# Attention loop of a four-layer block: the output step of a group stands ahead of the next pair's score reduction on VectorE

## The chip, the cores and the metric

The kernel runs on one core of a Trainium2 chip. The metric is the device time of one execution in microseconds. The kernel before took 2648.08 us (median of 3 runs, 2647.8 to 2650.65). The engines are called as the profile calls them: PE (TensorE: matmuls, and PEld for its weight loads), DVE (VectorE), ACT (ScalarE), POOL (GpSimd) and SP (SyncE, which issues most DMAs here).

## The reference, cut to what matters

Four layers are applied to x of 4 x 512 x 256. Each adds to x the output of a feed-forward part, fed by a "cond" part. In layers 0, 1 and 3 the cond part is an attention with 16 heads of 64, one shared key and value head, and one extra "null" key; layer 2 and the feed-forward parts are expert mixtures and a ternary linear map. The change lies in the attention alone:

```
x = x + _L0_ffn_ref(_L0_cond_ref(x, ...), L0_ffn_weight)      # attention, ternary linear
x = x + _L1_ffn_ref(_L1_cond_ref(x, ...), ...)                # attention, experts
x = x + _L2_ffn_ref(_L2_cond_ref(x, ...), ...)                # experts, experts
x = x + _L3_ffn_ref(_L3_cond_ref(x, ...), ...)                # attention, experts

# the attention (layers 1 and 3; layer 0 has a given bias and no l2norm)
sim = jnp.einsum('bhid,bjd->bhij', q, k) * SCALE + attn_bias
sim = jnp.where(causal, neg, sim)
sim = jnp.where(m, sim, neg)
attn = jax.nn.softmax(sim, axis=-1)
out = jnp.einsum('bhij,bjd->bhid', attn, v)
return ln(out.transpose(0, 2, 1, 3).reshape(b, n, HEADS * DIM_HEAD) @ Wout, g_out)
```

## The kernel before

The function `attention` is called three times, for layers 0, 1 and 3. Its unit of work is a **step** p: one pair of heads i (8 pairs), one block of 128 queries q (4 blocks) and one batch row b (4 rows), 128 steps in all. Since the mask is causal, block q has 128 x (q+1) keys, so a step is 128, 256, 384 or 512 keys wide. The blocks go in the order 0, 3, 1, 2 (`ORDER`), and the four steps that share i and q are a **group** G, of which there are 32 to a call. A group is named below by its width.

The order of the work is written out by hand, engine by engine, as a software pipeline over p. Nothing reorders it. In one iteration:

- **PE** (L905 to L913) does `scores(p + 2)`, then `turn(p - 1)`, in the third iteration of a group `turn_sums`, then `values(p - 4)`. `scores` fills one PSUM bank for each of the two heads, first the mask of both (L860), then keys times queries of both (L864). There are three such banks, `s_ps`, used in turn, so the first mask matmul of a step needs the banks of the step two before to have been read, and the second needs the first half of the step just before it to have been read (`s_read`, L859). `turn` transposes the probabilities through a PSUM tile `t_ps` (L876). `values` multiplies them with v into `o_ps` (L899), a single tile with a place for each of the group's four steps; the first `values` of the next group waits until the tile has been read (`out_ready`, L896).
- **DVE** (L797 to L805) does `largest(p + 1)`: for each head it adds the bias to the scores and keeps the largest of them (L774, which frees the score bank). In the first iteration of a group it does `put_out(p // B - 2)`: it multiplies `o_ps` by the reciprocal sums and stores the result (L793). It waits there for the last `values` of that group (`pv_done`). For every second step it copies the transposed probabilities out of PSUM (`take_pt`, L782), for steps of 128 keys always, and once in a group it takes reciprocals (`invert`, L786).
- **ACT** does the exponentials of step p (L818), the other `take_pt` copies (L830) and once in a group `take_rb` (L837), the copy of the reciprocal sums that `put_out` reads.
- **POOL** makes the sums and spreads the reciprocals (L747 to L755), and in layer 0 masks the diagonal of the bias (L737). **SP** loads the bias of a pair of heads two pairs ahead.

With p = 4G + 8, `put_out(G)` waits for `values(4G + 3)`, which PE does at the end of its iteration 4G + 7, and `largest(p + 1)` works on the scores 4G + 9, which PE makes at the start of that same iteration. The next thing on PE is `scores(4G + 10)`. This place, where the group G + 2 is being scored, is called a **boundary** below, and named by the width of the group G + 2.

Of the kernel before, what the change touches and what calls it, by code (L numbers as in the profile page):

```python
# [21 lines left out]
B, S, D = 4, 512, 256  # L22
# [630 lines left out]
def attention(nc, c, l, bias_of, causal_select):  # L653
# [6 lines left out]
    with ExitStack() as stack:  # L660
# [23 lines left out]
        def bias_ap(i, q, hh):  # L684

            return bias[i % 2][hh][:, P * (QT - 1 - q):S] if cosine else bias[i % 2][hh][q][:]

        def turn_of(p):

            return p + max(0, (p - 2) // B)  # L690

        def turn_of_sums(G):

            return min((B + 1) * G + B + 2, NP + G)
# [5 lines left out]
        def pt_and_turned(p):  # L700

            blocks = 2 * (steps[p][1] + 1)
            return pt[p % 4][:, 0:P * blocks].rearrange("p (c n s) -> p c n s", n=2, s=DH), turned_tile(turn_of(p), blocks)

        def group_ap(tile, G):

            i, q, _ = steps[B * G]
            return tile[:, :, q, 2 * i:2 * i + 2]

        def taken_by_vector(p):  # L710

            return steps[p][1] == 0 or p % 2 == 1

        @block.sync
        def _(sp):
            if cosine:
                sp.wait_ge(c.bands_stored, 32)
            for i in range(HP):
                if i >= 2:
                    sp.wait_ge(s_read, 2 * ROUND * (i - 1))  # L720
                if cosine:
                    for hh in range(2):
                        sp.dma_start(bias[i % 2][hh][:], bias_of(i, hh)).then_inc(bias_loaded[i % 2][0], 16)
                else:
                    for q in ORDER:
                        for hh in range(2):
                            sp.dma_start(bias[i % 2][hh][q][:], bias_of(i, hh, q)).then_inc(bias_loaded[i % 2][q], 16)
# [30 lines left out]
        @block.vector  # L758
        def _(dve):
            def largest(p):  # L760
                i, q, b = steps[p]
                n = P * (q + 1)
                if p % B == 0:
                    if causal_select:
                        dve.wait_ge(bias_ready, 2 * (p // B + 1))
                    elif p % ROUND == 0:
                        dve.wait_ge(bias_loaded[i % 2][0], 32 * (i // 2 + 1))
                for hh in range(2):
                    h = 2 * i + hh
                    dve.wait_ge(s_ready, 2 * p + hh + 1)  # L770
                    if p >= 4:
                        dve.wait_ge(p_ready, 2 * (p - 4) + hh + 1)

                    nc.vector.tensor_tensor_reduce(sc[p % 4][:, hh, 0:n], s_ps[(2 * p + hh) % 3][:, 0:n], bias_ap(i, q, hh), -1.0, c.nsn[:, b, q, h:h + 1],  # L774
                                                   ALU.add, ALU.min, nmax[:, b, q, h:h + 1]).then_inc(s_read, 1)

            def take_pt(p):
                e = turn_of(p)
                dve.wait_ge(turned, 2 * (e + 1))
                if p >= 4:  # L780
                    dve.wait_ge(pv_done, p - 3)
                nc.vector.tensor_copy(*pt_and_turned(p)).then_inc(t_copied[e % 2], 1)  # L782

            def invert(G):
                dve.wait_ge(sum_ready, G + 1)
                nc.vector.reciprocal(group_ap(rinv, G), group_ap(rsum, G)).then_inc(rinv_ready, 1)  # L786

            def put_out(G):
                i, q, _ = steps[B * G]
                e = turn_of_sums(G)  # L790
                dve.wait_ge(t_copied[e % 2], e // 2 + 1)
                dve.wait_ge(pv_done, B * (G + 1))
                nc.vector.tensor_tensor(c.out_t[:, i, :].rearrange("p (b q s) -> p b q s", b=B, q=QT)[:, :, q, :],  # L793
                                        o_ps[:], rb_sb[:], ALU.mult).then_inc(out_ready, 1)

            largest(0)
            for p in range(NP + B + 1):  # L797
                if p + 1 < NP:
                    largest(p + 1)
                if p % B == 0 and p > B:  # L800
                    put_out(p // B - 2)
                if 2 <= p < NP + 2 and taken_by_vector(p - 2):
                    take_pt(p - 2)
                if p % B == 1 and p > B:
                    invert(p // B - 1)  # L805
            dve.wait_ge(out_ready, NG)
# [43 lines left out]
        def _(pe):  # L850
# [40 lines left out]
            def values(p):  # L891
                _, q, b = steps[p]
                e = turn_of(p)
                pe.wait_ge(t_copied[e % 2], e // 2 + 1)
                if p % B == 0 and p:
                    pe.wait_ge(out_ready, p // B)  # L896
                for kb in range(q + 1):
                    for hh in range(2):
                        last = nc.tensor.matmul(o_ps[DH * hh:DH * (hh + 1), p % B, :], c.v[:, QT * b + kb, :],  # L899
                                                pt[p % 4][:, P * ((q + 1) * hh + kb):P * ((q + 1) * hh + kb + 1)], start=(kb == 0), stop=(kb == q))  # L900
                last.then_inc(pv_done, 1)
# [1103 lines left out]
```

## Time and profile before

| | |
|---|---|
| time, median of 3 runs | 2648.08 us (2647.8 to 2650.65) |
| the profiled execution | 2648.08 us, span 2646.1 us |
| PE busy | 2088.9 us (79%), mean granted clock 0.886 |
| DVE busy | 1094.4 us (41%) |
| ACT busy | 954.9 us (36%) |
| POOL busy | 674.2 us (25%) |
| L774 on DVE (`largest`) | 390.6 us in 768 instructions |
| L818 on ACT (exponentials) | 422.2 us in 768 |
| L899 on PE (`values`) | 293.2 us in 3840 |

The three attention loops run from about 143 to 404 us, 637 to 895 us and 1910 to 2172 us. In the picture of 40 slices (66 us each) they are where PE, DVE and ACT are all high: PE 9, DVE and ACT 8. The last us column of a group of the page is idle time of the engine just before the group, with what ended it. Durations of matmuls are of single instructions that overlap, since PE is a pipeline; a group's duration on the timeline is from its first start to its last end.

### The profile page before, as it was taken

The numbers are of one execution on the slowest core, as the hardware profiler recorded it, in microseconds if no ns is written. First come the engines' busy times: TensorE is split into PE (matmuls) and PEld (weight loads), VectorE is DVE, ScalarE is ACT, GpSimd is POOL, SyncE is SP. The second block draws the span as 40 slices with busy tenths as digits, with TensorE's granted clock in tenths as the row PEclk, the third lists the DMA queues.
The fourth block names the chain that finished last, engine by engine and source line by source line (L and its number), as shares of the span: only waits on it lengthen the run. The fifth ranks groups of instructions, "written<-read, shape, count | busy, mean of one in ns | idle before, by whom it ended". The sixth has DMA issues, their size and how long they took to land. (4 is left out here: it accounts for less than half of the span.)

```text
span 2646.1 us, 46415 instructions
## 1 busy us (share of the span) xinstructions
PE 2088.9 (79%) x16286; PEld 1476.9 (56%) x16287; DVE 1094.4 (41%) x3083; ACT 954.9 (36%) x2531; POOL 674.2 (25%) x1062
## 2 busy tenths in 40 slices
PE   2989998797999883799758833966799989459990
PEld 2557775554777563476545623853477766326660
DVE  5368882355888421000043321116478861211112
ACT  0268880055878300112112310113578760012220
POOL 2012121275111024200144253026711111230005
PEclk8999999998999995899858965988899999679995
DMA  2021106000000002223212341430000000611113
GB/s 80 8 61 42 42 22 221 20 1 17 18 18 18 19 0 98 69 95 130 75 57 82 107 145 48 159 129 8 16 18 18 18 20 1 215 66 46 46 36 102
DMA packets 105965, 158.31 MB, mean 60 GB/s; under 512 B 14586, under 2 KB 74896, under 8 KB 105772
## 3 DMA queue, kind: packets, MB, share of 16 engines
q1 hardware_dynamic: 89196, 112.77, 13.3%
q0 software_dynamic: 16576, 42.99, 4.8%
q8 instruction: 119, 1.95, 0.3%
q14 instruction: 74, 0.61, 0.1%
HBM read 120.53 MB, written 47.27 MB: 63 GB/s over the span
## 5 line engine op out<-in xcount | busy, mean ns | idle before, releaser
L818 ACT ACTIVATE att_pr<-all_h,att_nmax 128x128 f32<-128x128 f32 (+3 forms) x768 | 422.2, 552 | 93.2 <-DVE att_nmax L774 92.0
L774 DVE CUSTOM_DVE_ANT_0 all_h<-att_s_ps,att_bias,mem_nsn 128x128 f32<-128x128 f32 (+3 forms) x768 | 390.6, 546 | 136.0 <-PE att_s_ps L864 77.3
L899 PE MATMUL att_o_ps<-att_pt,mem_v 128*64 128x128 f32 x3840 | 293.2, 282 | 4.4 <-DVE mem_qt L793 1.5
L864 PE MATMUL att_s_ps<-mem_kt,mem_qt 64*128 64x512 f32 (+3 forms) x1536 | 290.8, 449 | 0.0
L876 PEld LDWEIGHTS att_t_ps<-all_ident,att_pr 64*128 64x128 f32 x3840 | 183.4, 139 | 107.9 <-issue 43.3
L899 PEld LDWEIGHTS att_o_ps<-att_pt,mem_v 128*64 128x64 f32 x3840 | 203.2, 136 | 31.7 <-issue 7.0
L876 PE MATMUL att_t_ps<-all_ident,att_pr 64*128 64x64 f32 x3840 | 188.3, 223 | 11.0 <-DVE att_pt L782 10.1
L754 POOL COPY att_rexp<-att_rinv 128x512 f32<-128x512 f32 x96 | 58.6, 610 | 514.5 <-DVE att_rinv L786 514.5
L1019 PE MATMUL out_y_ps<-out_wo,mem_qt 128*128 128x256 f32 x768 | 178.3, 385 | 8.9 <-ACT out_pn_t L967 8.9
L782 DVE COPY att_pt<-att_t_ps 128x256 f32<-128x256 f32 (+3 forms) x240 | 177.4, 739 | 1.0 <-PE att_t_ps L876 1.0
L1466 PE MATMUL exp_f_h_ps<-exp_f_xs_t,cw_f_w 128*128 128x512 f32 (+1 forms) x512 | 171.7, 494 | 1.5 <-DVE exp_f_xs_t L1503 1.5
L1478 PE MATMUL exp_f_y_ps<-cw_f_w,exp_f_hid 128*128 128x256 f32 x768 | 168.4, 379 | 0.0
L1019 PEld LDWEIGHTS out_y_ps<-out_wo,mem_qt 128*128 128x128 f32 x768 | 141.9, 190 | 41.5 <-issue 18.1
L1478 PEld LDWEIGHTS exp_f_y_ps<-cw_f_w,exp_f_hid 128*128 128x128 f32 x768 | 144.8, 190 | 19.5 <-issue 0.5
L860 PE MATMUL att_s_ps<-mem_kmask,all_ones_b 64*128 64x128 bf16 (+3 forms) x768 | 136.7, 312 | 24.0 <-DVE att_nmax L774 16.7
L1530 ACT ACTIVATE exp_f_hid<-exp_f_h_ps 128x512 f32<-128x512 f32 (+1 forms) x128 | 62.4, 490 | 243.0 <-PE exp_f_h_ps L1466 243.0
L818 ACT ACTIVATION_READ_ACCUMULATOR att_pr<-all_h,att_nmax 128x1 f32 x768 | 145.3, 189 | 0.0
L864 PEld LDWEIGHTS att_s_ps<-mem_kt,mem_qt 64*128 64x128 f32 x1536 | 136.8, 196 | 1.6
L1466 PEld LDWEIGHTS exp_f_h_ps<-exp_f_xs_t,cw_f_w 128*128 128x128 f32 x512 | 99.2, 194 | 68.3 <-issue 60.9
L830 ACT ACTIVATE att_pt<-att_t_ps 128x1024 f32<-128x1024 f32 (+1 forms) x144 | 116.7, 810 | 31.6 <-PE att_t_ps L876 31.6
L591 PE MATMUL in_q_ps<-in_wq,all_xt 128*128 128x512 f32 x256 | 119.5, 612 | 2.8 <-ACT all_xt L490 2.8
L1692 DVE COPY til_f_xs_t<-til_f_x_ps 128x256 f32<-128x256 f32 x40 | 17.0, 425 | 226.7 <-PE til_f_x_ps L1616 226.7
(310 smaller groups left out, 3091.1 us busy)
## 6 DMA issues: line engine op xcount, KB each, us to landing
cw_f_w<-in_L_ffn_w_dram SPq DMA_DIRECT2D x16, 1024.0 KB, 8.8
cw_f_w<-in_L_ffn_W_dram SPq DMA_DIRECT2D x16, 1024.0 KB, 8.3
band<-rev SPq DMA_DIRECT2D x2, 4096.0 KB, 27.0
att_bias<-band SPq DMA_DIRECT2D x32, 256.0 KB, 3.0
til_c_xs<-sorted SPq DMA_DIRECT2D x40, 128.0 KB, 2.1
expert<-til_c_ys POOLq DMA_DIRECT2D x40, 128.0 KB, 2.0
til_f_xs<-sorted SPq DMA_DIRECT2D x40, 128.0 KB, 2.0
expert<-til_f_ys POOLq DMA_DIRECT2D x40, 128.0 KB, 2.0
```

What stands on the lines that cost most here:

```text
L591: last = nc.tensor.matmul(q_ps[t % 2][:, n, :], c.xt[:, k, P * t:P * (t + 1)], wq[:, k, S * n:S * (n + 1)], start=(k == 0), stop=(k == KD ...
L774: nc.vector.tensor_tensor_reduce(sc[p % 4][:, hh, 0:n], s_ps[(2 * p + hh) % 3][:, 0:n], bias_ap(i, q, hh), -1.0, c.nsn[:, b, q, h:h + 1], ...
L782: nc.vector.tensor_copy(*pt_and_turned(p)).then_inc(t_copied[e % 2], 1)
L818: nc.scalar.activation(pr[p % 4][:, hh, 0:n], sc[p % 4][:, hh, 0:n], ACT.Exp, scale=-1.0, bias=nmax[:, b, q, h:h + 1], accum_out=rsum[:, b ...
L830: nc.scalar.activation(*pt_and_turned(p), ACT.Copy).then_inc(t_copied[e % 2], 1)
L860: nc.tensor.matmul(s_ps[k % 3][:, 0:n], c.ones_b[d, :], c.kmask[d, b, 0:n], start=True, stop=False)
L864: nc.tensor.matmul(s_ps[k % 3][:, 0:n], c.qt[d, i, tok], c.kt[d, b, 0:n], start=False, stop=True).then_inc(s_ready, 1)
L876: last = nc.tensor.transpose(t_ps[e % 2][:, n, (q + 1) * hh + kb, :], pr[p % 4][d, hh, P * kb:P * (kb + 1)], c.ident[d, d])
L899: last = nc.tensor.matmul(o_ps[DH * hh:DH * (hh + 1), p % B, :], c.v[:, QT * b + kb, :], pt[p % 4][:, P * ((q + 1) * hh + kb):P * ((q + 1) ...
L1019: nc.tensor.matmul(y_ps[b % 2][:, q, :], c.out_t[:, p, S * b + P * q:S * b + P * (q + 1)], wo[:, p, :], start=(p == 0), stop=False)
L1466: last = nc.tensor.matmul(h_ps[f % 4][:, 0:cap], w1_sb[n][:, k, P * f:P * (f + 1)], xs_t[n][:, k, :], start=(k == 0), stop=(k == KD - 1))
L1478: last = nc.tensor.matmul(y_ps[(YT * n + t // 2) % 2][:, t % 2, :], hid[n][:, f, P * t:P * (t + 1)], w2_sb[n][:, f, :], start=(f == 0), st ...
```

## The change

On DVE the two pieces `put_out` and `largest(p + 1)` change places in the iterations in which both stand. Nothing else is touched.

```diff
             largest(0)
             for p in range(NP + B + 1):
+                if p % B == 0 and p > B:
+                    put_out(p // B - 2)
                 if p + 1 < NP:
                     largest(p + 1)
-                if p % B == 0 and p > B:
-                    put_out(p // B - 2)
                 if 2 <= p < NP + 2 and taken_by_vector(p - 2):
                     take_pt(p - 2)
```

The order of PE, ACT, POOL and SP is the same row for row. On DVE, at a boundary of 384 keys in layer 0, before (each L774 comes with a row that reads out its result; `s_ps2`, `s_ps0` are the banks of the two heads, `rb_sb` the reciprocal sums):

```order
L782 COPY att0_pt1<-att0_t_ps0 128x512
L774 ISA all_h,att0_nmax<-att0_s_ps2,att0_bias002,mem0_nsn 128x384
L774 ISA att0_nmax 128x1
L774 ISA all_h,att0_nmax<-att0_s_ps0,att0_bias012,mem0_nsn 128x384
L774 ISA att0_nmax 128x1
L793 TENSOR_TENSOR mem0_qt<-att0_o_ps,att0_rb_sb 128x4x128
L774 ISA all_h,att0_nmax<-att0_s_ps1,att0_bias002,mem0_nsn 128x384
```

The same place of the changed kernel:

```order
L782 COPY att0_pt1<-att0_t_ps0 128x512
L793 TENSOR_TENSOR mem0_qt<-att0_o_ps,att0_rb_sb 128x4x128
L774 ISA all_h,att0_nmax<-att0_s_ps2,att0_bias002,mem0_nsn 128x384
L774 ISA att0_nmax 128x1
L774 ISA all_h,att0_nmax<-att0_s_ps0,att0_bias012,mem0_nsn 128x384
L774 ISA att0_nmax 128x1
L774 ISA all_h,att0_nmax<-att0_s_ps1,att0_bias002,mem0_nsn 128x384
```

L793 moved ahead of the four rows of one step, and stands right behind the copy L782. At a boundary of 512 keys, before, where a copy follows L793:

```order
L782 COPY att0_pt1<-att0_t_ps0 128x256
L774 ISA all_h,att0_nmax<-att0_s_ps0,att0_bias103,mem0_nsn 128x512
L774 ISA att0_nmax 128x1
L774 ISA all_h,att0_nmax<-att0_s_ps1,att0_bias113,mem0_nsn 128x512
L774 ISA att0_nmax 128x1
L793 TENSOR_TENSOR mem0_qt<-att0_o_ps,att0_rb_sb 128x4x128
L782 COPY att0_pt2<-att0_t_ps0 128x256
L774 ISA all_h,att0_nmax<-att0_s_ps2,att0_bias103,mem0_nsn 128x512
```

And in the changed kernel:

```order
L782 COPY att0_pt1<-att0_t_ps0 128x256
L793 TENSOR_TENSOR mem0_qt<-att0_o_ps,att0_rb_sb 128x4x128
L774 ISA all_h,att0_nmax<-att0_s_ps0,att0_bias103,mem0_nsn 128x512
L774 ISA att0_nmax 128x1
L774 ISA all_h,att0_nmax<-att0_s_ps1,att0_bias113,mem0_nsn 128x512
L774 ISA att0_nmax 128x1
L782 COPY att0_pt2<-att0_t_ps0 128x256
L774 ISA all_h,att0_nmax<-att0_s_ps2,att0_bias103,mem0_nsn 128x512
```

Here too one row moved past the four rows of one step; the copy stays behind them.

## Rows read from the trace of the kernel before

**Rows 1.** Windows: stretch, its us, busy us (instructions) by engine, PE clock, DMA share.

```profile
638.00:897.00 259.00, 248.92 (x3577) 181.82 (x3577) 205.49 (x656) 202.02 (x624) 37.78 (x129) 0.98 0.05 15
1960.00:2090.00 130.00, 126.79 (x1868) 92.58 (x1866) 106.22 (x341) 105.15 (x325) 19.19 (x66) 1.00 0.06 19
...
550.00:580.00 30.00, 26.27 (x115) 15.55 (x114) 18.30 (x27) 18.26 (x23) 26.85 (x27) 1.00 0.01 1
```

**Rows 2.** Waits of the whole program: who for whom, us, times, longest.

```profile
DVE mem_qt L793 <- PE att_o_ps L899: 41.9, 75, 2.9
...
PEld att_s_ps L860 <- DVE att_nmax L774: 62.6, 216, 5.1
...
PEld att_t_ps L876 <- DVE att_pt L782: 33.0, 69, 0.9
```

**Rows 3.** The page's group of the `values` matmuls; last is idle time before them.

```profile
L899 PE MATMUL att_o_ps<-att_pt,mem_v 128*64 128x128 f32 x3840 | 293.2, 282 | 4.4 <-DVE mem_qt L793 1.5
```

**Rows 4.** Timeline, 384-key boundary, layer 3: start us, us, engine, line.

```profile
2065.25 0.62 DVE L774 CUSTOM_DVE_ANT_0 all_h<-att_s_ps,att_bias,mem_nsn 128x384 f32<-128x384 f32 x1 [0.66 <-PE att_s_ps L864]
...
2065.38 1.09 PE L899 MATMUL att_o_ps<-att_pt,mem_v 128*64 128x128 f32 x16
...
2065.79 0.08 DVE L774 DVE_READ_ACCUMULATOR2_ANT att_nmax<- 128x1 f32 x1
...
2066.41 0.34 PE L860 MATMUL att_s_ps<-mem_kmask,all_ones_b 64*128 64x384 bf16 x2
...
2066.59 0.69 DVE L793 TENSOR_TENSOR mem_qt<-att_o_ps,att_rb_sb 128x512 f32<-128x512 f32 x1 [0.18 <-PE att_o_ps L899]
```

**Rows 5.** Timeline, 128-key boundary, layer 3.

```profile
2072.73 0.66 PE L899 MATMUL att_o_ps<-att_pt,mem_v 128*64 128x128 f32 x8
...
2073.32 0.23 PE L860 MATMUL att_s_ps<-mem_kmask,all_ones_b 64*128 64x128 bf16 x2
...
2073.51 0.69 DVE L793 TENSOR_TENSOR mem_qt<-att_o_ps,att_rb_sb 128x512 f32<-128x512 f32 x1 [0.67 <-PE att_o_ps L899]
...
2074.11 0.34 DVE L774 CUSTOM_DVE_ANT_0 all_h<-att_s_ps,att_bias,mem_nsn 128x128 f32<-128x128 f32 x1
...
2074.38 0.08 DVE L774 DVE_READ_ACCUMULATOR2_ANT att_nmax<- 128x1 f32 x1
```

**Rows 6.** Timeline, 256-key boundary, layer 3.

```profile
2088.76 0.44 PE L899 MATMUL att_o_ps<-att_pt,mem_v 128*64 128x128 f32 x4
...
2089.13 0.28 PE L860 MATMUL att_s_ps<-mem_kmask,all_ones_b 64*128 64x256 bf16 x2
...
2089.31 0.69 DVE L793 TENSOR_TENSOR mem_qt<-att_o_ps,att_rb_sb 128x512 f32<-128x512 f32 x1 [0.45 <-PE att_o_ps L899]
...
2090.32 0.08 DVE L774 DVE_READ_ACCUMULATOR2_ANT att_nmax<- 128x1 f32 x1
```

**Rows 7.** Timeline, 512-key boundary, layer 3.

```profile
2080.15 0.75 DVE L774 CUSTOM_DVE_ANT_0 all_h<-att_s_ps,att_bias,mem_nsn 128x512 f32<-128x512 f32 x1 [0.58 <-PE att_s_ps L864]
...
2080.16 0.88 PE L899 MATMUL att_o_ps<-att_pt,mem_v 128*64 128x128 f32 x12
...
2080.97 0.39 PE L860 MATMUL att_s_ps<-mem_kmask,all_ones_b 64*128 64x512 bf16 x2
...
2082.05 0.28 PE L876 MATMUL att_t_ps<-all_ident,att_pr 64*128 64x64 f32 x4
...
2082.43 0.74 DVE L774 CUSTOM_DVE_ANT_0 all_h<-att_s_ps,att_bias,mem_nsn 128x512 f32<-128x512 f32 x1
...
2083.10 0.08 DVE L774 DVE_READ_ACCUMULATOR2_ANT att_nmax<- 128x1 f32 x1
...
2083.24 0.39 PE L860 MATMUL att_s_ps<-mem_kmask,all_ones_b 64*128 64x512 bf16 x1
...
2084.20 0.77 PE L876 MATMUL att_t_ps<-all_ident,att_pr 64*128 64x64 f32 x16
...
2084.40 0.75 DVE L774 CUSTOM_DVE_ANT_0 all_h<-att_s_ps,att_bias,mem_nsn 128x512 f32<-128x512 f32 x1
```

## The prediction, made before the changed kernel was run

> **What bounds the kernel now.** I read the page first for the share of the engines, then windows over one of the three attention loops, then the waits, and last the timeline around single boundaries. One attention loop takes 259 us in the second call, and PE is busy for 248.9 of them; in an inner stretch of it, 130 us of the third call, for 126.8, or 97.5%, at full clock, while DVE is at 82% and ACT at 81% [rows 1]. So a loop runs at the pace of PE. The waits agree. The 216 waits of PE's weight loads for a freed score bank sum to 62.6 us, 0.29 us each [rows 2], and many of these are the 0.17 us that a satisfied wait shows as well. DVE on the other hand has time to spare, and spends part of it at `put_out`: it waited 75 times of 96, 41.9 us in all, for `values` [rows 2]. That is the wait to look at, for it ends with the last `values` of a group, the piece that stands last in PE's iteration. At 384 keys: `values` starts at 2065.38 and lasts 1.09, so ends at 2066.47; `put_out` starts at 2066.59, 0.12 later; PE's next `scores` started at 2066.41 and waits for nothing [rows 4].
>
> **The change, part by part.** There are 128/4 = 32 groups in a call. `put_out` and `largest(p + 1)` stand in one iteration for p = 8, 12, ... 124, so 30 times a call and 90 times in all; the last two `put_out` of a call have no `largest` beside them and stay where they are. No instruction, DMA or semaphore is added or removed. What moves is one DVE instruction of 0.69 us, and with it its wait.
>
> Before, `largest` of the step 4G + 9 ran while PE did `turn` and `values`, and `put_out` then ran while PE did the next `scores` and `turn`. Both were covered. Now `put_out` stands first and holds DVE until `values` has ended. Queued behind it are the two halves of `largest(4G + 9)`, and for the first of them PE waits: the second mask matmul of `scores(4G + 10)` writes the bank that this half reads. PE can issue one mask matmul, and then stands until `put_out` and half a `largest` have gone by. Only the copies of DVE and the exponentials of ACT for step 4G + 9 stand behind as well, and PE wants those one or two iterations later, by when it is itself late by the same amount.
>
> The price of a boundary is the new start of the second mask matmul less the old start of the first, less 0.1 us, since one mask matmul is already done when PE waits. That 0.1 is from a place where PE waited this way: from the mask matmul that had waited, 2083.24, to the next `turn`, 2084.20, is 0.96, against 2082.05 - 2080.97 = 1.08 where neither waited; I round to 0.1 for all widths. From the end of the read-out of `largest` to the mask matmul is 0.06 (2083.10 + 0.08 = 2083.18, then 2083.24) [rows 7]. From the start of `put_out` to the next instruction of DVE is 0.60 (2073.51 to 2074.11) [rows 5].
>
> - 384 keys, 24 times. `put_out` starts where it started, 2066.59, since it already waited. `largest` starts at 2067.19, its read-out comes 0.54 later (2065.25 to 2065.79) and takes 0.08: 2067.81. PE goes on at 2067.87, against 2066.41: 1.46, less 0.1 is 1.36 us [rows 4].
> - 128 keys, 21 times. The next `largest` behind `put_out` was of the same width before, so its read-out, 2074.38 + 0.08 = 2074.46, is what the moved one will show. 2074.52 - 2073.32 - 0.1 = 1.10 us [rows 5].
> - 256 keys, 24 times. In the same way 2090.32 + 0.08 + 0.06 = 2090.46, less 2089.13 and 0.1: 1.23 us [rows 6].
> - 512 keys, 21 times. Here `put_out` did not wait, for the two halves of `largest` take until after `values`. Now it can start 0.12 after `values`, at 2080.16 + 0.88 + 0.12 = 2081.16. `largest` starts at 2081.76, is read out 0.67 later (2082.43 to 2083.10): 2082.51, and PE goes on at 2082.57. In this stretch DVE is behind, and PE already waited at the next `scores`, so part comes back. The next `largest` starts at best 1.16 behind a mask matmul that waited (2083.24 to 2084.40), at 2083.73 against 2082.43: a shift of 1.30 us, which everything behind it keeps [rows 7].
>
> The sum: 24 x 1.36 = 32.6, 21 x 1.10 = 23.1, 24 x 1.23 = 29.5 and 21 x 1.30 = 27.3, together 112.5 us. The rows are of layer 3; the loops of the other two layers do the same steps at the same pace, and the select of layer 0's bias on POOL is not on the changed path. The profiled execution took 2648.1 us, 2.0 beside its span of 2646.1, and is the median of the runs, so I add to it: 2648.1 + 112.5 = 2761 us (4.2% slower).
>
> What is gained on the other side: `o_ps` is read earlier in relation to `scores`, so the first `values` of the next group never waits for it. It waited for 1.5 us in the whole program [rows 3], which is the whole of that gain and lies within the rounding.
>
> The bounds. At the least PE loses the step of `put_out`, 0.60 a boundary, if all of `largest` fitted into places where PE waits already: 90 x 0.60 = 54 us. At the most the whole row of `put_out` and both halves of `largest` count: 0.12 + 0.60 and twice 0.27, 0.40, 0.54 and 0.67 by width (the two middle ones and the last as above, 0.27 from 2074.11 to 2074.38, 0.40 as an estimate between 0.27 and 0.54), on average 0.72 + 2 x 0.47 = 1.66, or 149 us [rows 4, 5, 7]. I take the four worked values, because each is the chain of one boundary read off its own rows.
>
> **The rivals.**
>
> 1. *The other waits of PE take part of it back.* After a stall DVE and ACT have caught up, so PE may no longer wait for the copies (33.0 us of its weight loads) and for the score banks (62.6 us) [rows 2]. If half of these 95.6 us went, the loss would be 112.5 - 48 = 65 us, time 2713. Against it: DVE ends the same list of work about as late behind PE as before, since what stalls PE is DVE, and in the 512-key stretch I have counted it.
> 2. *The lateness of DVE spreads.* Exponentials start late, `turn` waits for them, and the whole bound of 149 us is paid: 2797. For it speaks that ACT is 81% busy and can't make up fast. Against it, `turn` of step 4G + 9 comes two iterations after its scores are read.
> 3. *The clock of PE falls.* PE's granted clock is 1.00 (2.4 GHz) in the inner stretch where PE is 97.5% busy, and the stalls would bring it to about 97.5/1.145, 85% (259 us becoming 259 + 37.5). But between 550 and 580 us PE was busy 26.27 of 30 us, 88%, in shorter and longer gaps, and the clock stayed at 1.00 [rows 1]. If the loops fell to 0.90, their PE work of some 3 x 248.9 = 747 us would take a ninth more, 83 us, time 2844. The Trainium skill, "TensorE: Matmul & The Clock Gate", section "A second HAM failure mode: psum-queue depth-cycling", says that frequent short idle times between groups of matmuls, from cycling through PSUM banks, can make the clock swing between its two levels; this kernel will have just such stalls. By that rule this rival would hold, and by the trace it has little for it.
> 4. *The early `put_out` is free or better (the other side).* The mechanism: the third score bank lets PE run on past the boundary, and the tile `o_ps` is freed sooner, which saves the 1.5 us of rows 3: 2646.6 us. It would decide if `put_out` began at least one step and one half `largest`, 0.60 + 0.27 + 0.14 = 1.0 us, before PE comes to the second mask matmul. The trace has it the other way round: `put_out` begins 0.18 after the first [rows 4, 5, 6], since both follow the same `values`. That is so on 75 of 96 occasions [rows 2]; at the rest DVE is the late one, and the new order makes it later.
>
> **How the numbers follow.** The forecast 2761 has 0.70, rival 1 has 0.11, rival 2 0.11, rival 3 0.05 and rival 4 0.03. The forecast's own range is 2740 to 2785 (0.25 us a boundary either way). Taking in rival 1 in part and rival 2 to near its end gives 2715 to 2797. A difference under 0.2%, 5 us, is about what a measurement of this kernel cannot tell from none: rival 4 falls there for most of its chance. So slower has 0.97, same 0.02, faster 0.01.
>
> **What the changed profile would show.** DVE's wait at L793 for L899 grows from 41.9 us to about 150: before, DVE was free at 2065.25 - 0.66 = 2064.59 and `put_out` began at 2066.59, so 2.0 us at 384 keys [rows 4], and 2080.15 - 0.58 = 2079.57 to 2081.16, 1.6 us, at 512 [rows 7], somewhat less at the others. PE's waits at L860 for L774 grow by about as much as the time does, 90 of them over 1 us, each ending 0.06 behind a read-out. In those places one L860 stands alone, then the gap, then the second, as at 512 keys now. L899's own wait for L793 goes to nothing. Each loop grows by 37 us and nothing outside the three loops does. If the gaps at L860 are there but shorter than 1 us, or the waits for L782 shrink by tens of us, it is rival 1; if waits of L876 for L818 appear, rival 2; if PEclk in the loops is under 0.95, rival 3. The prediction is wrong in its first step if `put_out` begins earlier than 0.1 us behind the end of `values`, or if PE doesn't wait at the second mask matmul.

## The result, and the profile after

The changed kernel takes 2781.43 us (median of 4 runs, 2777.18 to 2785.35) against 2649.36 us before (median of 4, 2647.8 to 2655.44): a ratio of 1.0493, 95% interval 1.047 to 1.0516. It is slower by 132 us, where 2761, slower by 112.5, was forecast. The profiled execution took 2783.28 us with a span of 2781.3, 135.2 more than the span of before. What is read from a trace below, here and in the experiments, is of one execution of each kernel.

From the page of the changed kernel, three of the costliest groups (busy us, mean ns, then the engine's idle time before them and what ended it):

```profile
L774 DVE CUSTOM_DVE_ANT_0 all_h<-att_s_ps,att_bias,mem_nsn 128x128 f32<-128x128 f32 (+3 forms) x768 | 391.9, 548 | 155.3 <-PE att_s_ps L864 100.5
...
L899 PE MATMUL att_o_ps<-att_pt,mem_v 128*64 128x128 f32 x3840 | 302.7, 289 | 1.3 <-DVE mem_qt L793 1.3
...
L860 PE MATMUL att_s_ps<-mem_kmask,all_ones_b 64*128 64x128 bf16 (+3 forms) x768 | 163.4, 313 | 119.0 <-DVE att_nmax L774 114.8
```

The `largest` instructions cost what they did. The `values` matmuls, 293.2 us before [rows 3], take 302.7 us: their mean went from 282 to 289 ns although nothing about them was changed. It is the first sign of what the forecast missed. Their own wait for L793 was 1.5 us and is 1.3, and PE's whole idle time before them 4.4 us and is 1.3.

The waits of the changed kernel (who for whom, total us, times, longest):

```profile
PEld att_s_ps L860 <- DVE att_nmax L774: 167.7, 261, 5.1
...
DVE mem_qt L793 <- PE att_o_ps L899: 151.4, 96, 2.9
PE att_s_ps L860 <- DVE att_nmax L774: 114.8, 105, 4.8
...
PEld att_t_ps L876 <- DVE att_pt L782: 33.0, 69, 0.9
...
PEld att_t_ps L876 <- ACT att_pr L818: 5.5, 29, 0.4
```

`put_out` waited 41.9 us before and waits 151.4 now (about 150 was forecast). PE's weight loads waited 62.6 us for score banks and wait 167.7 [rows 2], 105 more, where an increase about as large as that of the time was forecast: the first mask matmul of each boundary runs inside the stall, and part of the added time, as the next views show, is no wait. Of the 90 waits of PE at the second mask matmul, the 21 at 128 keys last 0.97 us, just under the 1 us that was forecast for all. The wait for the copies L782 stayed at 33.0 us, 69 times, to the digit [rows 2].

The timeline of the changed kernel at the same kind of boundary as rows 4, 384 keys in layer 3 (start us, us, engine, line):

```profile
2143.82 1.09 PE L899 MATMUL att_o_ps<-att_pt,mem_v 128*64 128x128 f32 x16
...
2144.85 0.33 PE L860 MATMUL att_s_ps<-mem_kmask,all_ones_b 64*128 64x384 bf16 x1
2145.04 0.69 DVE L793 TENSOR_TENSOR mem_qt<-att_o_ps,att_rb_sb 128x512 f32<-128x512 f32 x1 [2.01 <-PE att_o_ps L899]
2145.64 0.61 DVE L774 CUSTOM_DVE_ANT_0 all_h<-att_s_ps,att_bias,mem_nsn 128x384 f32<-128x384 f32 x1
2146.18 0.08 DVE L774 DVE_READ_ACCUMULATOR2_ANT att_nmax<- 128x1 f32 x1
...
2146.32 0.33 PE L860 MATMUL att_s_ps<-mem_kmask,all_ones_b 64*128 64x384 bf16 x1 [1.13 <-DVE att_nmax L774]
```

Each link is where it was forecast: `values` ends at 2144.91, `put_out` begins 0.13 later, after a wait of 2.01 us; `largest` follows 0.60 later, its read-out ends 0.62 later, at 2146.26; PE's second mask matmul starts 0.06 behind it. The first started at 2144.85, so the two are 1.47 us apart; the forecast had 1.46.

The loops can be measured from the first to the last L793 of each: 240.3, 239.7 and 239.5 us before, 286.3, 281.1 and 285.6 us in the changed kernel. They grew by 46.1, 41.5 and 46.1 us, 133.7 together, which is all but 1.5 us of the 135.2; 37.5 each was forecast. The intervals from one L793 to the next show where. Two of them, each between two rows, on the timeline of DVE in the changed kernel:

```profile
2058.92 0.69 DVE L793 TENSOR_TENSOR mem_qt<-att_o_ps,att_rb_sb 128x512 f32<-128x512 f32 x1 [1.26 <-PE att_o_ps L899]
...
2070.46 0.69 DVE L793 TENSOR_TENSOR mem_qt<-att_o_ps,att_rb_sb 128x512 f32<-128x512 f32 x1 [2.01 <-PE att_o_ps L899]
...
2135.01 0.69 DVE L793 TENSOR_TENSOR mem_qt<-att_o_ps,att_rb_sb 128x512 f32<-128x512 f32 x1 [1.25 <-PE att_o_ps L899]
...
2145.04 0.69 DVE L793 TENSOR_TENSOR mem_qt<-att_o_ps,att_rb_sb 128x512 f32<-128x512 f32 x1 [2.01 <-PE att_o_ps L899]
```

Both pairs run from a 256-key boundary to a 384-key one, the same work. One takes 11.54 us, the other 10.03. In all three loops there are 24 such intervals, 12 of the short kind, and 12 that are 1.5 us longer; within a loop every other kind of interval repeats to 0.03 us, but for the last one behind a 384-key boundary, which is 0.5 us shorter in both kernels. Windows over the first of the two pairs, the changed kernel (stretch, its us, busy us by engine, then PEclk, DMA share, GB/s):

```profile
2055.00:2058.00 3.00, 2.63 (x48) 1.89 (x48) 2.47 (x7) 3.00 (x9) 0.41 (x2) 1.00 0.00 0
2058.00:2061.00 3.00, 1.95 (x33) 1.45 (x30) 1.69 (x6) 2.48 (x9) 0.00 (x0) 0.94 0.02 5
2061.00:2062.00 1.00, 1.00 (x17) 0.88 (x16) 1.00 (x5) 0.81 (x5) 0.00 (x0) 0.50 0.08 16
2062.00:2063.00 1.00, 1.00 (x14) 1.00 (x12) 1.00 (x2) 0.43 (x2) 0.00 (x0) 0.50 0.03 8
2063.00:2064.00 1.00, 1.00 (x10) 0.67 (x8) 0.03 (x1) 0.00 (x0) 0.77 (x2) 0.50 0.00 0
2064.00:2065.00 1.00, 1.00 (x18) 0.79 (x18) 0.50 (x3) 0.22 (x1) 0.00 (x0) 0.97 0.00 0
```

PE stood still for 1.05 us of 2058 to 2061, and from 2061 to 2064 it was granted 0.50, that is 1.2 GHz, and then 2.4 GHz again. The timeline shows the stall and the same matmuls at both levels (PE, changed kernel):

```profile
2060.07 0.28 PE L860 MATMUL att_s_ps<-mem_kmask,all_ones_b 64*128 64x256 bf16 x1 [1.05 <-DVE att_nmax L774]
...
2061.58 1.97 PE L899 MATMUL att_o_ps<-att_pt,mem_v 128*64 128x128 f32 x16
...
2064.64 1.09 PE L899 MATMUL att_o_ps<-att_pt,mem_v 128*64 128x128 f32 x16
```

Sixteen `values` take 1.97 us in one place and 1.09 in the other. So at this point there was a theory with two parts: the boundaries cost what the chain says, and the rest, 12 x 1.5 = 18 us, is the clock's. The rivals were that the boundaries were priced too low throughout, and that DVE's lateness spreads.

### The profile page after: what moved, and what is told of

Read it like the earlier page. It is cut to its first block and busy times, and to the rows that moved or that the text cites. A ratio compares the mean times of both kernels' runs of the same rounds, so it can differ in the third digit from the quotient of the medians.

```text
span 2781.3 us, 46415 instructions
## 1 busy us (share of the span) xinstructions
PE 2132.1 (77%) x16286; PEld 1509.2 (54%) x16287; DVE 1099.3 (40%) x3083; ACT 965.5 (35%) x2531; POOL 674.8 (24%) x1062
## 5 line engine op out<-in xcount | busy, mean ns | idle before, releaser
L818 ACT ACTIVATE att_pr<-all_h,att_nmax 128x128 f32<-128x128 f32 (+3 forms) x768 | 423.4, 553 | 190.2 <-DVE att_nmax L774 189.0
L774 DVE CUSTOM_DVE_ANT_0 all_h<-att_s_ps,att_bias,mem_nsn 128x128 f32<-128x128 f32 (+3 forms) x768 | 391.9, 548 | 155.3 <-PE att_s_ps L864 100.5
L864 PE MATMUL att_s_ps<-mem_kt,mem_qt 64*128 64x512 f32 (+3 forms) x1536 | 308.3, 461 | 0.0
L899 PE MATMUL att_o_ps<-att_pt,mem_v 128*64 128x128 f32 x3840 | 302.7, 289 | 1.3 <-DVE mem_qt L793 1.3
L860 PE MATMUL att_s_ps<-mem_kmask,all_ones_b 64*128 64x128 bf16 (+3 forms) x768 | 163.4, 313 | 119.0 <-DVE att_nmax L774 114.8
L876 PEld LDWEIGHTS att_t_ps<-all_ident,att_pr 64*128 64x128 f32 x3840 | 197.5, 143 | 101.0 <-issue 35.1
L899 PEld LDWEIGHTS att_o_ps<-att_pt,mem_v 128*64 128x64 f32 x3840 | 210.4, 140 | 27.6 <-issue 1.6
L876 PE MATMUL att_t_ps<-all_ident,att_pr 64*128 64x64 f32 x3840 | 197.7, 228 | 11.1 <-DVE att_pt L782 10.1
L782 DVE COPY att_pt<-att_t_ps 128x256 f32<-128x256 f32 (+3 forms) x240 | 177.7, 740 | 1.0 <-PE att_t_ps L876 1.0
L860 PEld LDWEIGHTS att_s_ps<-mem_kmask,all_ones_b 64*128 64x128 bf16 x768 | 49.7, 94 | 214.1 <-DVE att_nmax L774 167.7
L1019 PEld LDWEIGHTS out_y_ps<-out_wo,mem_qt 128*128 128x128 f32 x768 | 141.9, 190 | 41.5 <-issue 18.1
L818 ACT ACTIVATION_READ_ACCUMULATOR att_pr<-all_h,att_nmax 128x1 f32 x768 | 144.7, 188 | 0.0
L793 DVE TENSOR_TENSOR mem_qt<-att_o_ps,att_rb_sb 128x512 f32<-128x512 f32 x96 | 66.4, 692 | 151.4 <-PE att_o_ps L899 151.4
```

The lines of the kernel that those rows point to most:

```text
L818: nc.scalar.activation(pr[p % 4][:, hh, 0:n], sc[p % 4][:, hh, 0:n], ACT.Exp, scale=-1.0, bias=nmax[:, b, q, h:h + 1], accum_out=rsum[:, b ...
L860: nc.tensor.matmul(s_ps[k % 3][:, 0:n], c.ones_b[d, :], c.kmask[d, b, 0:n], start=True, stop=False)
L864: nc.tensor.matmul(s_ps[k % 3][:, 0:n], c.qt[d, i, tok], c.kt[d, b, 0:n], start=False, stop=True).then_inc(s_ready, 1)
L876: last = nc.tensor.transpose(t_ps[e % 2][:, n, (q + 1) * hh + kb, :], pr[p % 4][d, hh, P * kb:P * (kb + 1)], c.ident[d, d])
L1019: nc.tensor.matmul(y_ps[b % 2][:, q, :], c.out_t[:, p, S * b + P * q:S * b + P * (q + 1)], wo[:, p, :], start=(p == 0), stop=False)
```

## Experiments

**One width at a time.** Four kernels put `put_out` first only where the new group has one width. The edit, for 128 keys (`== 1`, `== 2`, `== 3` for the others):

```diff
             for p in range(NP + B + 1):
+                first = p < NP and steps[p][1] == 0
+                if first and p % B == 0 and p > B:
+                    put_out(p // B - 2)
                 if p + 1 < NP:
                     largest(p + 1)
-                if p % B == 0 and p > B:
+                if not first and p % B == 0 and p > B:
                     put_out(p // B - 2)
```

> put_out goes ahead of largest at the 21 boundaries of 128 keys only. Chain theory (each boundary costs PE the wait for the values, the output step and half a largest; the trace of the changed kernel gives 0.98 us for this width, the prediction said 1.10): +21 to +23 us, and no fall of PE's clock inside the loops. Rival (the whole excess of 133 over 112 us lies in under-priced boundaries, so each width costs 19% over its term): +27 us. Rival (a single kind of boundary is absorbed by PE's other waits): under +10 us.

> Only the 24 boundaries of 256 keys are changed. Chain theory: 1.33 us each from the changed kernel's trace (predicted 1.23), +30 to +32 us, with no falls of the clock or hardly any, since PE stands still once in a cycle of four groups. Under-priced boundaries: +35 us. If the falls of the clock come from this stall alone (all twelve were right behind one of 256 keys): some +45 us and PEclk under 1.00 behind it.

> Only the 24 boundaries of 384 keys are changed. Chain theory: 1.47 us each from the changed kernel's trace (predicted 1.36), +33 to +35 us and clock 1.00. Under-priced boundaries: +39 us.

> Only the 21 boundaries of 512 keys are changed. Chain theory: 1.32 us each (predicted 1.30, with part given back by the wait PE has there already), +27 to +28 us, clock 1.00. Under-priced boundaries: +32 us. The sum of the four runs of this kind: 112 to 116 us if the clock makes the rest, 133 if the boundaries do.

Measured, as ratio to the kernel before with its interval, and by the growth of the three loops in the trace (first to last L793, as above; the last column is the prediction's price):

| keys | ratio | interval | loops grew | boundaries | us each | forecast |
|---|---|---|---|---|---|---|
| 128 | 1.0097 | 1.0076 to 1.0118 | 20.6 us | 21 | 0.98 | 1.10 |
| 256 | 1.0182 | 1.0162 to 1.0203 | 51.8 us | 24 | 1.33 in 11, 2.85 in 13 | 1.23 |
| 384 | 1.0143 | 1.0122 to 1.0165 | 35.1 us | 24 | 1.46 | 1.36 |
| 512 | 1.0117 | 1.0096 to 1.0138 | 27.5 us | 21 | 1.31 | 1.30 |

The medians of the four kernels grew by 23.8, 48.4, 37.1 and 29.0 us. Under-pricing throughout is out: two widths cost more than forecast, one the same, one less. The surprise is 256 keys. I had expected few falls of the clock with a single stall in a cycle of four groups, or none; what came is the third case named there, some 45 us more with only these boundaries changed. There were 13 in this kernel, one more than with all widths changed, and none in the loops of the three others beyond those that the kernel before has at the loops' start. The trace of the 256-key kernel, two windows around one of its stalls and the stall itself (its line 863 is L860 of before):

```profile
2062.00:2066.00 4.00, 2.58 (x39) 1.51 (x36) 2.75 (x7) 3.48 (x12) 0.20 (x1) 1.00 0.02 4
2066.00:2070.00 4.00, 4.00 (x43) 3.42 (x44) 2.48 (x8) 2.07 (x8) 0.77 (x2) 0.57 0.01 2
```

```profile
2065.91 0.28 PE L863 MATMUL att_s_ps<-mem_kmask,all_ones_b 64*128 64x256 bf16 x1 [1.05 <-DVE att_nmax L774]
```

PE was busy 2.58 of 4 us, at full clock, and then all of the next 4 us with 0.57 granted. The stall of 1.05 us is no longer than those at other widths (0.97, 1.13 and 1.21 us at 128, 384 and 512 keys). What sets it apart is its neighbour: a little before it, PE waits for the long copy of a 512-key step, which it did before the change too and still does. First the kernel before, then the changed kernel, where the two matmuls that waited start 2.3 us apart:

```profile
2025.28 0.71 PE L876 MATMUL att_t_ps<-all_ident,att_pr 64*128 64x64 f32 x16 [0.37 <-DVE att_pt L782]
...
2133.82 0.71 PE L876 MATMUL att_t_ps<-all_ident,att_pr 64*128 64x64 f32 x16 [0.37 <-DVE att_pt L782]
...
2136.16 0.28 PE L860 MATMUL att_s_ps<-mem_kmask,all_ones_b 64*128 64x256 bf16 x1 [1.05 <-DVE att_nmax L774]
```

That the two together make the difference fits all the runs: the earlier wait stands alone 24 times in the kernels of the other three widths, and the long stall stands alone at 128, 384 and 512 keys, and neither brings the clock down by itself. But no run takes the earlier wait away and leaves the stall, so it is argued and not shown. Nor is the pair enough: all 24 boundaries of 256 keys have it, and 13 saw a fall here and 12 in the changed kernel. What decides between them stays open.

As measured, the four growths sum to 135.0 us, which the sum test set down above would have given to under-priced boundaries. It is the 13 long intervals that decide: without them, 13 x 1.52 = 19.8 us, the growths sum to 20.6 + 32.0 + 35.1 + 27.5 = 115.2 us.

**Filling the stall.** The changed kernel, with PE repeating the first mask matmul while it waits, at all boundaries:

```diff
                     if k >= 3:
                         pe.wait_ge(s_read, k - 2)
+                    again = (16, 8, 5, 4)[q] if hh == 0 and p % B == 2 and p >= 2 * B + 2 else 0
+                    for _ in range(again):
+                        nc.tensor.matmul(s_ps[k % 3][:, 0:n], c.ones_b[d, :], c.kmask[d, b, 0:n], start=True, stop=True)
                     nc.tensor.matmul(s_ps[k % 3][:, 0:n], c.ones_b[d, :], c.kmask[d, b, 0:n], start=True, stop=False)
```

> The changed kernel, and in its stalls PE repeats the first mask matmul of the step 16, 8, 5 or 4 times (128, 256, 384, 512 keys), each over the last one's result, about 0.85 us of the 1.0 to 1.5 us that it stands still. Clock theory (the twelve short falls of PE's clock in the loops cost 1.5 us each and come from PE standing still): the falls go, PEclk 1.00 in the loops, 2648 + 115 = 2763 to 2766 us, 18 us faster than the changed kernel's 2781. Rival (the 20 us over the forecast are not the clock's): 2781 us or more, since PE has more to do.

Measured: 2761.23 us (2760.58 to 2762.36), ratio 1.0434, interval 1.0415 to 1.0452. Each against the kernel before as it was timed beside it, that is 113.6 us of loss where the changed kernel had 132.1, so 18.5 us less, with more work on PE. The loops grew by 38.4, 38.4 and 38.3 us, 115.1 together, and all 24 intervals behind 256-key boundaries are now of the short kind. Two windows over its loops, and one place where the filling is seen (lines 862 and 863 are the repeats and L860 of before):

```profile
700.00:970.00 270.00, 259.56 (x3568) 187.65 (x3565) 188.71 (x594) 187.91 (x568) 34.86 (x118) 1.00 0.05 14
2050.00:2250.00 200.00, 192.84 (x2658) 139.50 (x2656) 141.06 (x452) 140.16 (x430) 25.82 (x88) 1.00 0.05 15
```

```profile
2126.29 0.98 PE L862 MATMUL att_s_ps<-mem_kmask,all_ones_b 64*128 64x384 bf16 x5
2127.11 0.32 PE L863 MATMUL att_s_ps<-mem_kmask,all_ones_b 64*128 64x384 bf16 x1
2127.76 0.33 PE L863 MATMUL att_s_ps<-mem_kmask,all_ones_b 64*128 64x384 bf16 x1 [0.32 <-DVE att_nmax L774]
```

The stall at 384 keys has shrunk from 1.13 to 0.32 us, and the second mask matmul still starts 2127.76 - 2126.29 = 1.47 us after the first: the time is set by DVE, and what PE does meanwhile changes nothing but the clock. This isolates the clock's part: 133.7 - 115.1 = 18.6 us for 12 falls, 1.55 us each. The 115.1 are also the sum of the four kernels of one width without their long intervals.

**Filling two stalls of the four** (`(0, 8, 0, 4)` for `(16, 8, 5, 4)`):

> The same filling at the boundaries of 512 and 256 keys only (4 and 8 repeats). All twelve falls of the clock came right behind a 256-key boundary, the second of two stalls in the stretch where PE also waits for copies. Clock theory: filling these two is enough, 2764 us. If any stall can bring the clock down: falls now turn up behind other boundaries, and the time lies between 2764 and 2781.

Measured: 2758.43 us (2757.52 to 2760.24), ratio 1.042, interval 1.0402 to 1.0439, loops grown by 115.2 us, every interval of the short kind. The profiled executions of the two filled kernels, 2760.58 and 2760.24 us, do not differ. Filling only the boundaries of 512 and 256 keys is enough. The unfilled stalls at 128 and 384 keys, 0.97 and 1.13 us, did not bring the clock down once.

**The output step between the halves.** `largest` takes an argument and calls `put_out` behind its first half:

```diff
-            def largest(p):
+            def largest(p, between=None):
...
                                                    ALU.add, ALU.min, nmax[:, b, q, h:h + 1]).then_inc(s_read, 1)
+                    if hh == 0 and between is not None:
+                        put_out(between)
...
+                boundary = p % B == 0 and p > B
                 if p + 1 < NP:
-                    largest(p + 1)
-                if p % B == 0 and p > B:
+                    largest(p + 1, p // B - 2 if boundary else None)
+                elif boundary:
                     put_out(p // B - 2)
```

> put_out stands between the two halves of largest. Chain theory: PE waits only for the first half, which is early again, so nearly all of the loss goes; left are about 0.15 us at 384 and 0.33 us at 512 keys, where the next largest starts later and PE comes to it soon: 2650 to 2662 us. Rival 2 of the prediction (DVE's lateness itself spreads to exponentials and transposes): about half the loss stays, 2700 us or more.

Measured: 2660.23 us (2659.8 to 2662.01), ratio 1.0053, interval 1.0035 to 1.0071. The loops grew by 13.2 us; the interval behind a 384-key boundary by 0.26 us, a 512-key boundary costs 0.34, the other two nothing. Moving one instruction of DVE back behind half a `largest` recovers nine tenths of the loss. So it is the freeing of one score bank, by the first half, that PE waits for, and not the lateness of DVE as such. At 384 keys I had said 0.15, from a start of the next `largest` 0.3 us later and half of it covered; 0.26 is nearly all of it.

**The wait without the instruction.** `put_out` stays behind `largest`; only its wait is taken ahead:

```diff
+                if p % B == 0 and p > B:
+                    dve.wait_ge(pv_done, B * (p // B - 1))
                 if p + 1 < NP:
                     largest(p + 1)
                 if p % B == 0 and p > B:
                     put_out(p // B - 2)
```

> put_out is where it was; only its wait for the values is put ahead of largest as well. Chain theory: the 0.60 us of the instruction are taken out of each boundary's price, 0.87 at 384, 0.73 at 256, 0.38 at 128, and 1.0 at 512 keys, where the instruction then stands ahead of the next largest: 21 + 18 + 8 + 21 = 67 us, 2715 us. If the wait alone made the loss: 2765 us. If the instruction alone did: 2650 us.

Measured: 2714.34 us (2713.34 to 2717.9), ratio 1.0254, interval 1.0236 to 1.0272. The loops grew by 64.4 us (67 expected), with no fall of the clock, and the wait is now on `largest`:

```profile
DVE all_h L774 <- PE att_o_ps L901: 132.5, 90, 1.9
```

Ninety waits, the number of boundaries. The wait ahead of `largest` makes 64 of the 115 us, the instruction standing in front makes the rest. The split is not quite clean: behind the first `largest`, `put_out` now delays the next one, and the expectation counted that in the 1.0 us at 512 keys.

**The instruction without the wait.** A multiplication of 128 x 512 on a tile of its own, in front of `largest` at the 90 boundaries of the kernel before:

```diff
+                if p % B == 0 and p > B and p + 1 < NP:
+                    nc.vector.tensor_tensor(spare[:], spare[:], spare[:], ALU.mult).then_inc(spared, 1)
+                    spares[0] += 1
+                    dve.wait_ge(spared, spares[0])
                 if p + 1 < NP:
                     largest(p + 1)
```

> The kernel before, with a spare DVE multiplication of 128 x 512 on its own tile in front of largest at the 90 boundaries, without put_out's wait. Chain theory: DVE was waiting for the scores there (0.6 us or more), so largest starts at most 0.1 us later: 2648 to 2655 us. If DVE's work at this place counted whatever it waits for: 90 x 0.6 = 54 us, 2702 us.

Measured: 2652.35 us, ratio 1.0013, interval 1.0001 to 1.0026; the loops grew by 4.8 us. DVE has room for such an instruction as long as it doesn't first wait for PE. Behind the wait the same kind of instruction costs 115 - 64 = 51 us, 0.57 a boundary, since there it is part of the chain.

**PE covers the stall.** The changed kernel, with `turn` ahead of `scores` in the boundary iterations:

```diff
+                late = p % B == 0 and p >= 2 * B
-                if p + 2 < NP:
+                if p + 2 < NP and not late:
                     scores(p + 2)
                 if 1 <= p <= NP:
                     turn(p - 1)
+                if p + 2 < NP and late:
+                    scores(p + 2)
```

> The changed kernel, and in the boundary iterations PE does the transposes ahead of the scores, so they cover part of the stall. Chain theory: 0.33 us is covered at 384, 0.46 at 128, 0.59 at 256 and 0.28 at 512 keys; left are 1.14, 0.52, 0.74 and 1.04: 27 + 11 + 18 + 22 = 78 us, 2726 us, and fewer falls of the clock. Rival (the later scores make DVE late in turn, and nothing is won): 2765 to 2781 us.

Measured: 2741.0 us (2739.24 to 2744.44), ratio 1.0347, interval 1.0322 to 1.0373; loops grown by 92.8 us, no falls of the clock. Against 115.1 this wins 22 us, where 37 were expected. At 256 keys the price falls from 1.33 to 0.84, at 128 from 0.98 to 0.61, at 384 only from 1.46 to 1.35 and at 512 not at all. I had overlooked that the first mask matmul already stood in the stall. Now the transposes stand there and the mask matmul too must still fit ahead of the second: at 384 keys that takes 0.17 us (from 2142.67 to 2142.84, the step over the mask matmuls in a `scores` of the changed kernel that didn't wait) off the 0.33. The same step is 0.07, 0.12 and 0.23 us at 128, 256 and 512 keys. Taken off the 0.46, 0.59 and 0.28 us expected there, it leaves 0.39, 0.47 and 0.05, against 0.37, 0.49 and none measured. This kernel also bears on the clock: at 256 keys it has the wait of 0.37 us and a stall of 0.52, at 512 keys a stall of 1.05 us by itself, as long as the one behind which the clock fell, and it had no fall.

None of these beats the kernel before: there `put_out` waits in time that DVE has to spare. That no order of these pieces would beat it is not shown.

## Why the prediction was right, and where it was not

- *A loop runs at the pace of PE; `put_out`'s wait ends with the last piece of PE's iteration.* Right. Of the 133.7 us, 115 are the chain that was written down; the rest is not its work.
- *The price of a boundary.* The four values, 1.36, 1.10, 1.23 and 1.30, measured 1.46, 0.98, 1.33 and 1.31. The distance between the two mask matmuls came out as forecast, 1.47 for 1.46 at 384 keys. What was wrong is the flat 0.1 us taken off for the mask matmul already done: nothing comes back at 384 and 256 keys, since the `values` that follow start 1.15 us behind the second mask matmul (2147.47 to 2146.32) as they did behind the first in the kernel before (from 2066.41 [rows 4] to 2067.56). At 128 keys 0.22 comes back: the mask matmuls are 1.20 apart and the loss is 0.98 (rival 4 below says why). The errors of both signs nearly cancel, which is luck: 112.5 forecast, 115.1 measured without the falls of the clock.
- *The clock stays at 2.4 GHz.* This step failed, and it makes 18.6 of the 21 us between the 112.5 forecast and the 133.7 measured. The 2781 us still lie in the forecast's range of 2740 to 2785, but that range was made for errors of 0.25 us a boundary; that it was wide enough for the clock is luck. I had argued from a stretch with PE busy at 88% and clock 1.00 [rows 1]. The average over a loop was the wrong thing to compare. In the second loop of the 256-key kernel PE is busy for 243.79 of 258 us and the clock fell five times; in that of the 384-key kernel it is busy for 236.48 of 251.3 us, the same 94%, and the clock did not fall. The places to look at were those where a new stall comes close behind a wait that PE already had. Rival 3 was the right mechanism with the wrong size, 83 us for 18.6. The rule quoted there from the Trainium skill, "TensorE: Matmul & The Clock Gate", section "A second HAM failure mode: psum-queue depth-cycling", held: short idle times between groups of matmuls did make the clock swing between its two levels, here at a cost of 1.5 us a time, and at one kind of boundary in four.
- *Rival 1, other waits take part back.* The waits for the copies L782 stayed at 33.0 us; what came back is the 0.22 at 128 keys and the 0.3 at 512 that was already in the sum. So this rival had almost nothing of its 48 us.
- *Rival 2, the lateness spreads.* Waits of PE's weight loads for L818 are 5.5 us, and were 7.4 before. The kernel with `put_out` between the halves rules it out.
- *Rival 4, free or better.* Its gain was there, and was 3.1 us, not 1.5: all of PE's idle time before `values` went from 4.4 us [rows 3] to 1.3. The 1.5 that the prediction read there is the sum of four waits, one of 0.44 us at the end of each loop and one of 0.15 at a 128-key boundary. The other 20 boundaries of 128 keys have the same wait, a little shorter than what the profile puts a name to. All 21 are gone; the three at the loops' ends are for a `put_out` that did not move, and stay. One of the 21, in the kernel before, and the same place of another group in the changed kernel:

```profile
1948.67 0.88 PE L899 MATMUL att_o_ps<-att_pt,mem_v 128*64 128x128 f32 x12 [0.15 <-DVE mem_qt L793]
...
2155.23 0.88 PE L899 MATMUL att_o_ps<-att_pt,mem_v 128*64 128x128 f32 x12
```

At 0.15 us a time, this is the larger part of the 0.22 us that came back at 128 keys; the other 0.07 is the step over the mask matmul already done. It is lost beside the 134 us.

## What to carry to other kernels

An engine with time to spare can still set the pace by the order of what it waits for. Before moving an instruction that waits ahead of one that frees a buffer, find who wants that buffer next, and price the wait, the instruction and what stands behind it up to the release, as one chain; the three runs above show that the instruction alone costs 5 us there, the wait alone 64, both 115. Then look at the clock at the places where a new stall falls close to an old one, and not as a mean over the loop.

## What the runs showed of the hardware

- A stall of PE of about 1 us can cost 1.5 us more through the clock. It did so in 12 of 24 places where a wait of 0.36 to 0.46 us had just gone before it (in the one shown the two matmuls that waited start 2.3 us apart), in 13 of 24 when only these stalls were there, and in none of the places of three other widths, with stalls of 0.97 to 1.21 us, though these recur every cycle of four groups. Sixteen `values` took 1.97 us in such a fall and 1.09 outside it.
- Matmuls that compute nothing new, issued into a stall, kept the clock up at no cost in time: 18.6 us of the loops were won with 16, 8, 5 or 4 repeats at a boundary, and as much with 8 and 4 at two of the four widths.
- The chain between the engines was the same to 0.01 us wherever it was read: 0.12 or 0.13 us from the modelled end of a group of matmuls to the start of `put_out`, and 0.06 us from the end of DVE's read-out to the matmul that waited for it.
